# One image's low-pass pyramid woven into the channel pipeline of the next image

### What is the reference?

```python
x = x + conv3x3(gn(x))          # dense, 32 to 32 channels
x = x + spectral(gn(x))         # 32 x 32 Fourier modes, mixed over channels
x = x + box17x17(gn(x))         # mean filter of each channel
x = x + pyramid(gn(x))          # three levels
```

### Which lines change?

The loops over images become one loop over steps for each engine, a step for every channel of the four images. Group m of the pyramid (m from 0 to 31) starts in step 41 + 4m, and its pieces are spread over the following steps by a lag of 0 to 11; the statistics' chain of an image is spread over steps 5 to 10 after its last channel's. PSUM is dealt so that the box's second product has one bank instead of two, the spectral column products one instead of two, the pyramid's rows one instead of two, and both lower levels share one. The column sums `uw` and the second level have one buffer instead of two, the first level three instead of four; statistics and norms are doubled. VectorE now runs `box_add` ahead of `spec_add` in a step. A group's input is fetched again when the next group is finished, not after the whole image. The arithmetic stays as it is.

```diff
-        uw = [conv_mem[:, 1024 * e:1024 * (e + 1)].rearrange("p (c r n) -> p c r n", c=4, r=2) for e in range(2)]
-        L1 = [conv_mem[:, 2048 + 512 * e:2560 + 512 * e].rearrange("p (c n) -> p c n", c=4) for e in range(4)]
-        L2 = [conv_mem[:, 4096 + 256 * e:4352 + 256 * e].rearrange("p (c n) -> p c n", c=4) for e in range(2)]
-
-        R = [work[0:64, 5120 + 512 * e:5632 + 512 * e].rearrange("p (c n) -> p c n", c=4) for e in range(4)]
+        uw = work[:, 5120:6144].rearrange("p (c r n) -> p c r n", c=4, r=2)
+        L1 = [work[:, 6144 + 512 * e:6656 + 512 * e].rearrange("p (c n) -> p c n", c=4) for e in range(3)]
+        L2 = conv_mem[:, 4096:4352].rearrange("p (c n) -> p c n", c=4)
+
+        R = [work[0:64, 7680 + 512 * e:8192 + 512 * e].rearrange("p (c n) -> p c n", c=4) for e in range(3)]
+
+        bsts = [bst[:, :, :], of_bst1[:, 384:576].rearrange("p (c s) -> p c s", s=6)]
+        norms = [norm2[:, :, :], of_bst1[:, 576:672].rearrange("p (n g) -> p n g", n=6)]
 
         ps = ctx.enter_context(nc.psum_tensor("ps", [P, 8, 512], F32))
         ps_mean, ps_var, ps_col = ps[:, 7, 0:G], ps[:, 7, G:2 * G], ps[:, 7, 2 * G:2 * G + 2]
...
+
+        STEPS = 41 + 4 * 8 * B + 11
+
+        def group_at(step, lag):
+            m = step - lag - 41
+            return m // 4 if m >= 0 and m % 4 == 0 and m // 4 < 8 * B else None
+
+        def image_of_stats(step, at):
+            m = step - at - C
+            return m // C if m >= 0 and m % C == 0 and m // C < B else None
 
...
+            def cols(m):
+                k, g = m // G, m % G
+                b = ORDER[k]
+                if m:
...
+            def spec(n):
+                if n % 2 == 0:
+                    pe.wait_ge(S["u_ready"], n // 2 + 1)
+                if n >= 2:
+                    pe.wait_ge(S["spec_added"], n - 1)
+                for r in range(2):
...
+            def box2(n):
+                pe.wait_ge(S["thi_ready"], n + 1)
+                pe.wait_ge(S["tlo_ready"], n + 1)
+                if n:
...
+            def rows1(m):
+                pe.wait_ge(S["uw_ready"], m + 1)
+                if m:
+                    pe.wait_ge(S["l1_ready"], m)
+                for r in range(2):
+                    last = mm(ps[:, 6, :].rearrange("p (c n) -> p c n", c=4), d1v[:, r, :], uw[:, :, r, :], start=r == 0, stop=r == 1)
+                last.then_inc(S["rows1_done"], 1)
...
+            def low2(m):
+                pe.wait_ge(S["l1_ready"], m + 1)
+                if m:
+                    pe.wait_ge(S["l3_placed"], m)
+                low(L1[m % 3], d2v, 0, 64).then_inc(S["low2_done"], 1)
+
+            def low3(m):
+                pe.wait_ge(S["l2_ready"], m + 1)
+                pe.wait_ge(S["l2_placed"], m + 1)
+                low(L2, d3v, 256, 32).then_inc(S["low3_done"], 1)
...
+            for n in range(STEPS + 1):
+                m = group_at(n, 2)
+                if m is not None:
+                    rows1(m)
+                m = group_at(n, 4)
+                if m is not None:
+                    low2(m)
+                if n < C * B:
+                    spec(n)
+                if 2 <= n < C * B + 2:
+                    box1(n - 2)
+                if n % 2 == 1 and (n + 3) // 2 < G * B:
+                    k = image_of_stats(n, 7)
+                    if k is not None:
+                        pe.wait_ge(S["mean_read"], k + 1)
+                    k = image_of_stats(n, 9)
+                    if k is not None:
+                        pe.wait_ge(S["summed"], k + 1)
+                    cols((n + 3) // 2)
+                if 3 <= n < C * B + 3:
+                    box2(n - 3)
+                m = group_at(n, 5)
+                if m is not None:
+                    low3(m)
+                for which in range(2):
...
+            def columns_out(m):
+                place, g = PLACE[ORDER[m // G]], m % G
+                act.wait_ge(S["col_done"], m + 1)
+                act.activation(U[m % 4], ps[:, 5, 0:256], ident, bias=scales[:, 1, place, g:g + 1],
+                               scale=scales[:, 0, place, g:g + 1]).then_inc(S["u_ready"], 1)
+
...
+            def left(m):
+                k, g = m // 8, m % 8
+                act.wait_ge(S["uw_ready"], m + 1)
+                for gi in range(2 * g, 2 * g + 2):
+                    xo = X[1 - k % 2][:, 2 * gi:2 * gi + 2, :, 0:128].rearrange("p c r w -> p (c r) w")
+                    last = act.activation(xo, xo, ident, bias=norms[k % 2][:, 5, gi:gi + 1], scale=norms[k % 2][:, 4, gi:gi + 1])
+                last.then_inc(S["left_added"], 1)
+
+            columns_out(0)
+            for n in range(STEPS + 1):
+                if n % 2 == 0 and n // 2 + 1 < G * B:
+                    columns_out(n // 2 + 1)
+                for lag, stage in ((3, first_out), (5, second_out), (6, third_out)):
+                    m = group_at(n, lag)
+                    if m is not None:
+                        stage(m)
+                if n < C * B:
+                    high(n)
+                if 2 <= n < C * B + 2:
+                    sums_high(n - 2)
+                k = image_of_stats(n, 9)
+                if k is not None:
+                    act.wait_ge(S["summed"], k + 1)
+                    act.activation(st[:, 2, 0:G], st[:, 5, 0:G], ACT.Sqrt).then_inc(S["std_ready"], 1)
+                m = group_at(n, 4)
+                if m is not None:
+                    left(m)
 
...
+            for n in range(STEPS + 1):
+                for at, stage in ((7, stats_variance), (9, stats_sum), (10, stats_norm)):
+                    k = image_of_stats(n, at)
+                    if k is not None:
+                        stage(k)
+                if 4 <= n < C * B + 4:
+                    box_add(n - 4)
+                if n < C * B:
+                    spec_add(n)
+                if 5 <= n < C * B + 5:
+                    box_count(n - 5)
+                k = image_of_stats(n, 5)
+                if k is not None:
+                    stats_mean(k)
+                for lag, stage in ((4, odd_rows), (0, columns_start), (1, columns_end), (2, right), (11, pyramid_add)):
+                    m = group_at(n, lag)
+                    if m is not None:
+                        stage(m)
+                if 2 <= n < C * B + 2:
+                    sums_low(n - 2)
 
 
 def kernel(x, L0_conv_weight, L0_conv_bias, L1_conv_coeff_real, L1_conv_coeff_imag, L1_conv_proj):
```

More of the change, by code:

```diff
@@ L244, in x_count, with x1_count @@
             return 16 * (b // 2 + 1)
+        def x1_count(k):
+            return (0, 64, 48, 80)[k]
+        STEPS = 41 + 4 * 8 * B + 11
[5 more added lines that the diff above has]
+            return m // C if m >= 0 and m % C == 0 and m // C < B else None
         LOAD_WITH = (4, 5, 6, 8, 9, 11, 12, 14)
@@ L296, in _, with fetch @@
                         chunk(b + 1, q)
-            def fetch(k):
-                for g in range(8):
-                    sp.dma_start(channels(1 - k % 2, g), x1_dram[ORDER[k], :, 4 * g:4 * g + 4]).then_inc(x1_in[k], 16)
+            def fetch(k, g):
+                sp.dma_start(channels(1 - k % 2, g), x1_dram[ORDER[k], :, 4 * g:4 * g + 4]).then_inc(x_in[1 - k % 2][g], 16)
             sp.wait_ge(S["mix_done"], 8)
[L303 to L312, removed]
+            for g in range(8):
+                fetch(1, g)
+            for m in range(8 * B):
+                k, g = m // 8, m % 8
+                if g == 0 and 1 <= k < B - 1:
+                    sp.wait_ge(stored[k - 1], 128)
+                    fetch(k + 1, 7)
+                sp.wait_ge(S["wave_added"], m + 1)
+                sp.wait_ge(S["right_added"], m + 1)
+                sp.wait_ge(S["left_added"], m + 1)
+                if g and k + 2 < B:
+                    sp.wait_ge(stored[k], 16 * g)
+                    fetch(k + 2, g - 1)
+                sp.dma_start(out[ORDER[k], :, 4 * g:4 * g + 4], channels(1 - k % 2, g)).then_inc(stored[k], 16)
             for k in range(B):
@@ L484, in _ @@
             pe.wait_ge(S["t_copied"], 8)
[L485 to L504, removed]
-                    for r in range(2):
[L506 to L515, removed]
-                    for wh in range(2):
[L517 to L575, removed]
@@ new lines, in _ @@
+            pe.wait_ge(S["scales_ready"], 1)
+            def cols(m):
+                k, g = m // G, m % G
+                b = ORDER[k]
+                if m:
+                    pe.wait_ge(S["u_ready"], m)
+                mm(ps[:, 5, 0:256], T[:, b % 2, 2 * g:2 * g + 2, :, :].rearrange("p o v j -> p (o v j)"), ev[:, b // 2, :],
+                   start=True, stop=True).then_inc(S["col_done"], 1)
+            def spec(n):
[4 more added lines that the diff above has]
+                for r in range(2):
+                    last = mm(ps[:, n % 2, 256 * r:256 * r + 256], U[n // 2 % 4][:, 128 * r:128 * r + 128],
+                              c("g")[:, W * (n % 2):W * (n % 2) + W], start=True, stop=True)
```

(170 more changed lines are left out.)

216 lines of the change are left out of this document (36 added, 180 removed).

### Where does the old version spend its time?

How to read it: one execution, slowest core, us unless ns; L and a number is a source line. 1 busy time by engine, 2 the same in 40 slices (tenths; PEclk the granted TensorE clock), 3 DMA queues, 4 the chain that set the end, 5 groups by cost and what they waited for, 6 DMA issues and landing times. The chain is left out here.

```text
span 1217.6 us, 27838 instructions
## 1 busy us (share of the span) xinstructions
PE 1070.4 (88%) x11484; PEld 943.4 (77%) x11484; DVE 981.4 (81%) x2197; ACT 545.8 (45%) x1007; POOL 318.5 (26%) x213
## 2 busy tenths in 40 slices
PE   0699989998999899999896996799778996899965
PEld 0699989998999899999785883588646884578734
DVE  7488848886787768865686999879996999969996
ACT  5323352335432442124454553845456553755446
POOL 0344014411343034411122440044301441034400
PEclk9999999999999999999997997999988998989988
DMA  9563177506861567200006000580016500330005
GB/s 389 207 253 133 54 318 267 209 21 276 320 228 43 233 267 255 74 1 1 1 2 276 1 2 1 212 341 1 2 69 269 215 1 2 146 131 1 1 36 241
DMA packets 27449, 167.38 MB, mean 137 GB/s; under 512 B 3168, under 2 KB 3296, under 8 KB 11872
## 3 DMA queue, kind: packets, MB, share of 16 engines
q1 hardware_dynamic: 23904, 141.04, 30.1%
q10 hardware_dynamic: 3456, 25.17, 5.0%
HBM read 107.47 MB, written 58.72 MB: 136 GB/s over the span
## 5 line engine op out<-in xcount | busy, mean ns | idle before, releaser
L356 PE MATMUL ps<-Whi,conv_mem 128*128 128x128 f16 x2048 | 345.1, 220 | 8.0 <-POOL conv_mem L757 8.0
L357 PE MATMUL ps<-Wlo,conv_mem 128*128 128x128 f16 x2048 | 345.1, 220 | 0.0
L358 PE MATMUL ps<-Whi,conv_mem 128*128 128x128 f16 x2048 | 345.0, 220 | 0.0
L780 POOL TENSOR_TENSOR conv_mem<-x,conv_mem 128x512 f16<-128x512 f32 x128 | 147.7, 1155 | 377.0 <-ACT conv_mem L684 377.0
L356 PEld LDWEIGHTS ps<-Whi,conv_mem 128*128 128x128 f16 x2048 | 201.1, 98 | 8.5 <-POOL conv_mem L757 5.7
L357 PEld LDWEIGHTS ps<-Wlo,conv_mem 128*128 128x128 f16 x2048 | 201.2, 98 | 0.0
L358 PEld LDWEIGHTS ps<-Whi,conv_mem 128*128 128x128 f16 x2048 | 201.2, 98 | 0.0
L684 ACT ACTIVATE conv_mem<-x 128x512 f16<-128x512 f32 x128 | 80.6, 630 | 155.1 <-DVE x L1096 155.1
L506 PE MATMUL ps<-cst,work 128*128 128x256 f32 x512 | 143.0, 405 | 0.0
L757 POOL TENSOR_TENSOR conv_mem<-conv_mem 128x1161 f16<-128x1161 f32 x32 | 74.2, 2321 | 253.0 <-ACT conv_mem L596 253.0
L519 PE MATMUL ps<-boxm,conv_mem 128*128 128x256 f16 x1024 | 132.7, 273 | 0.0
(11 more groups left out here) (182 smaller groups left out, 1830.4 us busy)
## 6 DMA issues: line engine op xcount, KB each, us to landing
x<-x_pairs SPq DMA_DIRECT2D x32, 1024.0 KB, 6.6
out<-x SPq DMA_DIRECT2D x32, 1024.0 KB, 3.9
x_dram<-x ACTq DMA_DIRECT2D x24, 1024.0 KB, 6.5
x<-x_dram SPq DMA_DIRECT2D x24, 1024.0 KB, 12.6
conv_mem<-x_blocks SPq DMA_DIRECT2D x32, 580.5 KB, 3.9
work<-x_blocks SPq DMA_DIRECT2D x32, 580.5 KB, 3.8
x<-coeff SPq DMA_DIRECT2D x8, 1024.0 KB, 6.0
cst<-const SPq DMA_DIRECT2D x1, 1290.0 KB, 21.9
```

What stands on the lines that cost most here:

```text
L356: mm(o, xh, Whi[:, d, :], start=d == 0, stop=False)
L357: mm(o, xh, Wlo[:, d, :], start=False, stop=False)
L358: last = mm(o, xl, Whi[:, d, :], start=False, stop=d == 3)
L780: gp.tensor_tensor(xlo[e].rearrange("p r w -> p (r w)"), X[h][:, ch, :, :].rearrange("p r w -> p (r w)"), xhi[e].rearrange("p r w -> p (r ...
```

### What were the times without the change?

| what | us |
|---|---|
| median of 3 runs | 1219.95 (1214.08 to 1221.2) |
| the profiled execution, its own time | 1219.36 |
| its span | 1217.6 |
| busy: TensorE, VectorE, ScalarE, GpSimd | 1070.4, 981.4, 545.8, 318.5 |
| start to start of two channels on VectorE, in the channel pipeline (848.97 to 851.50) | 2.53 |
| start to start of two pyramid groups on VectorE (905.69 to 910.89) | 5.20 |

### What happened to the run time?

Change in run time: +12.4%.

| kernel | median, us | ratio to the kernel before | profiled span, us | VectorE busy, us |
|---|---|---|---|---|
| before | 1220.58 | 1 | 1217.6 | 981.4 |
| changed | 1368.98 (1368.26 to 1369.58) | 1.1242 (1.1209 to 1.1275) | 1367.4 | 1055.2 |

The change makes the kernel 12% slower. Where the runs of one kernel stand in two groups, a slower and a faster one, ratios are taken from the faster runs. The span, the time from the first to the last instruction of the profiled execution, grew by 149.8 us. VectorE's busy time grew by 73.8 us of it, although it runs the same 2197 instructions, and its idle time by the other 76.0 us (from 236.2 to 312.2).

A forecast was written before the change was run, and what follows sets the result against it. The prediction took VectorE to set the pace where the change acts and summed 1220 - 43 + 25 + 39 + 14 = 1255 us; it predicted 1253 us, range 1222 to 1280.

The forecast's parts named there:

- The change leaves VectorE's work as it is: On VectorE: its work stays unchanged, so the change can take only its waits around the image boundaries.
- The wait for the spectral product behind the row product: TensorE's two products need about 3.0 us, VectorE has 1.3 us to fill it: 1.7 us a group, 39 us for about 23.
- 25 us before the weaving starts: Box addition ahead of spectral addition: the subtraction waits 0.66 us longer for ScalarE in some 37 steps, 25 us.
- 14 us for the last image's pyramid: Last image's groups, without channel work and with single buffers, take about 6.4 us instead of 5.2; with the drain, 14 us.
- 43 us won at the image boundaries: VectorE's waits of 14.4 us at each of three image boundaries are all the change can take: 43 us.

### Why was the prediction wrong?

The prediction was 1253 us in a range of 1222 to 1280, slower; the kernel took 1369 us. The direction held, and the size was off by 116 us. The main cause of the measured outcome is double. Weaving put VectorE's pyramid passes beside GpSimd's subtractions, and the two hold each other up: VectorE's busy time grew by 73.8 us, and with GpSimd's pass cut to 8 columns it fell back to 979 us and the kernel to 1282 us. And it put TensorE's row product, made at half clock (1.2 instead of 2.4 GHz), between VectorE's column sums and the spectral product: VectorE waited 83.8 us for the spectral product in the woven stretch, where one image's pyramid runs between the next image's channels, and with the spectral product moved ahead of the row product the wait was gone and the kernel took 1290 us.

- **"The change leaves VectorE's work as it is": this step failed.** The instructions are the same 2197, their durations are not. Passes that ran alone before now ran while GpSimd was subtracting: the small addition of 128 x 8 went from 0.17 to 1.04 us on average, the column pass from 1.22 to 1.89 us. Passes with one operand in PSUM (0.74 us for the spectral and for the box addition) and the counting pass, which reads one operand in SBUF (0.68 us), kept their durations in the same steps. In this part of the kernel before, those were the only passes that had run beside GpSimd, so the rows that were read gave no sign of the conflict. The unwoven kernel with 24 idle GpSimd passes added to each pyramid took 85 us more, in a single run, and VectorE's busy time was 88.5 us more. The Trainium skill, "SBUF — State Buffer", section "Who interferes with whom", says that a VectorE instruction with two SBUF inputs, or in a two-port mode, and a GpSimd instruction that reads SBUF contend for a shared pair of ports, and that whichever was issued first keeps the other out for its whole length. By that rule the trace agrees, with 1.12 us for the small addition behind GpSimd, and 1.99 instead of 1.16 us for GpSimd behind a column pass.
- **The wait for the spectral product behind the row product, 1.7 us a group and 39 us in all: right mechanism, mis-sized.** Measured were 83.8 us in 22 waits, 3.8 us each. The durations that the sum took for the row product and the spectral product, 1.98 and 1.08 us, had been read where TensorE ran at full clock. After TensorE had stood idle for the box's bank and for the column sums, the granted clock had fallen, and they took 3.78 and 1.91 us. With added products that kept TensorE busy they took 1.98 and 1.03 us and the wait fell to 39.1 us, the predicted size, with 1.69 us in 17 of 22 groups; without GpSimd's long passes it was 1.69 us in 10 of the 12 groups in which the clock was full. The Trainium skill, "TensorE: Matmul & The Clock Gate", section "HAM oscillation — how this bites in real kernels", describes a kernel that waits for DMA between short bursts of products and starts each burst at the low clock. The trace agrees in that all 22 row products of the woven stretch were made at the low clock, with a mean granted clock of 0.85 in the stretch; the waits of 2.65 and 0.88 us here are for VectorE and shorter than those of that kernel.
- **25 us before the weaving starts: the size held, the cause only in part.** A channel took 3.19 us instead of 2.53 for 36 channels, 24 us. The prediction gave it to the box addition's place ahead of the spectral one. With the order restored (in a kernel that also had GpSimd's pass cut short and the spectral product moved ahead) the stretch still went at 3.14 us, with VectorE waiting for TensorE instead of ScalarE, while the kernel before, in the same order but with two banks each for the box and the column products, runs at 2.53 us. So with single banks neither order is fast; that the banks are the cause, and which of them, wasn't tried.
- **14 us for the last image's pyramid, stretched by single buffers and banks: held.** Groups took 6.57 us where the clock was full, forecast at 6.4, and from the last image's first column pass to the end it was 67.3 us instead of 54.5, 13 us more.
- **43 us won at the image boundaries: consistent, not isolated.** In the woven stretch of the changed kernel, from 784 to 1266 us, VectorE was busy 398.2 of 482 us, and all but 2 us of the rest were waits for the spectral product and the box sums, so the boundary waits are gone there. Set against the measured losses, 1220 - 43 + 24 + 84 + 13 + 74 = 1372 us, and 1369 were measured. No run took the boundary waits alone.

With GpSimd's pass cut short, the spectral product moved ahead and the order of the additions restored, the kernel is at 1231 to 1261 us (with most of the low part left out). So most of what weaving could win here (43 us) was already spent on the slower start and the stretched end (24 and 13 us), before the conflict with GpSimd and the wait for the spectral product came on top. Which of the halved banks costs how much wasn't tried: all eight are in use.

### What carries over to other kernels?

Durations in a profile hold for the company that a pass kept there. Before passes are moved next to another engine's work, see whether the row was measured beside it. That goes above all for VectorE passes beside GpSimd that read two operands in SBUF or scale a tile from SBUF to SBUF (the column pass went from 1.22 to 1.89 us, the scaling of two 128x512 tiles from 1.00 to 1.82 us). Fill an engine's waits only after asking what the neighbours do in them: here 14 us of waits an image were to be filled, and about four pieces in each of its 8 groups then waited up to 1 us behind GpSimd. In an in-order engine a piece with a late input goes behind what the pace-setting engine needs next: moving the spectral product ahead of the row product on TensorE was worth 79 us.

### What did the runs show of the hardware that was not expected?

- A VectorE pass can take over six times its length behind a GpSimd pass (0.17 to 1.12 us), and a short one loses as much as a long one: the column pass went from 1.22 to 2.07 us. The trace books the wait as busy time, so it is found in mean durations and not in the table of waits.
- A queue of GpSimd passes alternates with VectorE's: beside it, passes over 16 values took 0.17 and 1.12 us in turn.
- Added, useless products on TensorE made the kernel 42 to 45 us faster in its two faster runs (22 us in the other two), because the clock stayed up for the products that VectorE waited for.
- The spread between runs of one kernel goes with the clock: the kernel with GpSimd's pass cut, the spectral product ahead and the additions' order restored took 1231 us at a mean granted clock of 0.98 and 1261 us at 0.944. In its profiled run (0.96) most groups of the last pyramid took 10.3 us and the last two 6.57 us.
